# Loads of the experts' weights described in pieces of 4 KB in place of 16 and 8 KB

**Profiler page.** One profiled execution on the slowest core, in us unless ns is written; L12 is line 12 of the kernel. 1 busy time (PEld: TensorE's weight loads), 2 busy tenths in 40 slices (PEclk: granted clock), 3 DMA queues, 4 the chain that ended last, 5 costly groups with the idle time before them and its releaser, 6 DMA issues.

```text
span 788.1 us, 15922 instructions; the slowest of 8 cores (776.1 to 788.1 us)
## 1 busy us (share of the span) xinstructions
PE 670.3 (85%) x5691; PEld 453.6 (58%) x5736; DVE 334.5 (42%) x888; ACT 281.1 (36%) x482; POOL 242.3 (31%) x233
## 2 busy tenths in 40 slices
PE   2477799799897997997999876999999995899990
PEld 2254585575665765756666554665757663656650
DVE  4446578387586684874867631110101000213000
ACT  3272642534436316343241201333333330333430
POOL 1242403504425026044240223343342413331321
PEclk9998899899999899999999995999999998899995
DMA  9999999999999999999999889599989899695743
GB/s 201 222 207 149 177 147 110 145 138 99 147 134 147 149 104 154 109 102 164 89 140 229 166 248 293 146 210 212 244 191 255 186 265 264 137 251 95 117 59 65
DMA packets 43332, 131.35 MB, mean 167 GB/s; under 512 B 7008, under 2 KB 7392, under 8 KB 40432
## 3 DMA queue, kind: packets, MB, share of 16 engines
q0 software_dynamic: 30160, 68.22, 65.2%
q1 hardware_dynamic: 12656, 60.95, 26.9%
q10 hardware_dynamic: 432, 1.08, 0.4%
HBM read 137.16 MB, written 62.30 MB: 253 GB/s over the span
## 4 chain that ended last, share of the span: by engine, by line
PE 54%; DVE 13%; DMA 12%; issue 9%; POOL 6%; ACT 2%; DVEq 1%; SPq 0%; POOLq 0%; ACTq 0%
PE P L697 14%; PE P L713 12%; PE P L661 10%; PE P L617 4%; DMA out<-yb,idx 4%; DMA xr<-x 3%; PE P L502 3%; POOL rstd L1201 3%; POOL metad L1216 2%; DVE stt L763 2%; DVE pb L813 2%; DMA out<-yb,meta 2%; DVE u L843 2%; PE P L684 2%; DVE gate L846 2%
## 5 line engine op out<-in xcount | busy, mean ns | idle before, releaser
L697 PE MATMUL P<-xst,ew 128*128 128x288 bf16 x1024 | 136.4, 291 | 14.2 <-ACT yb L1152 13.0
L661 PE MATMUL P<-x2T,wgu_sb 128*128 128x256 bf16 x1024 | 126.8, 287 | 0.5 <-DVE xr L977 0.4
L697 PEld LDWEIGHTS P<-xst,ew 128*128 128x128 bf16 x1024 | 99.1, 99 | 42.7 <-issue 17.6
L1000 DVE COPY xst<-P 128x1024 bf16<-128x1024 bf16 (+1 forms) x40 | 25.5, 638 | 219.5 <-PE P L684 219.5
L661 PEld LDWEIGHTS P<-x2T,wgu_sb 128*128 128x128 bf16 x1024 | 104.2, 103 | 18.9 <-issue 1.1
L713 PE MATMUL P<-ew,hT 128*128 128x512 bf16 x496 | 109.7, 379 | 0.9 <-issue 0.2
L1201 POOL TENSOR_TENSOR rstd<-gtmp,mhalf 128x16 bf16<-128x16 f32 x16 | 46.7, 2920 | 169.2 <-DVE gtmp L824 169.1
L1132 ACT ACTIVATE hT<-P 128x288 bf16<-128x288 f32 x128 | 51.4, 411 | 106.5 <-PE P L697 106.5
L1246 POOL DMA_INDIRECT out<-yb,meta x32 | 50.3, 1571 | 112.0 <-ACT yb L1143 83.6
L713 PEld LDWEIGHTS P<-ew,hT 128*128 128x128 bf16 x512 | 50.1, 98 | 58.9
L1143 ACT ACTIVATE yb<-P,meta 128x512 f32<-128x512 f32 x64 | 43.7, 687 | 71.3 <-PE P L713 65.0
(11 more groups left out here) (136 smaller groups left out, 834.1 us busy)
## 6 DMA issues: line engine op xcount, KB each, us to landing
wbd<-we POOLq DMA_DIRECT2D x56, 512.0 KB, 48.8
ew<-wbd SPq DMA_DIRECT2D x14, 2048.0 KB, 20.0
xr<-x SPq DMA_DIRECT2D x16, 512.0 KB, 19.2
out<-xr SPq DMA_DIRECT2D x16, 512.0 KB, 16.2
stage<-w SPq DMA_DIRECT2D x8, 1024.0 KB, 27.6
wgu_sb<-wgu POOLq DMA_DIRECT2D x1, 4096.0 KB, 65.2
x2rd<-x SPq DMA_DIRECT2D x16, 256.0 KB, 14.3
w1a_sb<-w1a POOLq DMA_DIRECT2D x1, 2048.0 KB, 28.0
```

Source lines behind the costliest of these rows:

```text
L661: mm = e.matmul(bank[:, GT * j:GT * j + GT], wgu[:, 2048 * k + col:2048 * k + col + 128], x2T[g % 2][:, GT * k:GT * k + GT], start=(k == 0 ...
L697: mm = e.matmul(bank[:, 0:HC], ew[e_ % 3][:, 1024 * k + 128 * f_:1024 * k + 128 * f_ + 128], xst[e_ % 2][:, CAP * k + HC * c:CAP * k + HC ...
```

**Starting point.**

| what | of the profiled execution |
| --- | --- |
| its time; span of its slowest core (core 6) | 789.71 us; 788.1 us |
| spans of the 8 cores | 776.1 to 788.1 us |
| TensorE matmuls busy | 670.3 us (85%) |
| DMA moved | 131.35 MB, mean 167 GB/s |
| SyncE's queue (q1) | 12656 packets, 60.95 MB |
| GpSimd's queue (q0) | 30160 packets, 68.22 MB |
| loads `ew<-wbd`, median from issue to landing | 20.0 us (14 of 2048 KB) |
| loads `stage<-w`, median from issue to landing | 27.6 us (8 of 1024 KB) |
| adds `out<-yb,idx` and `out<-yb,meta`, median to landing | 17.2 and 8.9 us |
| last four loads of parts issued by; last cast of a part; first matmul of expert 7 | 692.1; 725.0; 737.1 us |

**Computes.**

```python
def reference(x, ...):                      # x: (8, 2048, 1024) float32
    x = x + attention(layernorm(x))         # retention with 16 heads, gate w1, output w2
    h = layernorm(x).reshape(-1, 1024)
    probs = softmax(h @ router_w)           # 8 experts
    topw, topi = top_k(probs, 2)            # each token goes to 2 of them
    for e in range(8):                      # 1024x1024 weights w1[e], w2[e]
        ye = silu(h @ w1[e]) @ w2[e]
        x += combine[:, e] * ye             # combine is 0 where e was not chosen
    gate, up = split(h @ shared_gate_up)
    x += sigmoid(h @ shared_gate_w) * ((silu(gate) * up) @ shared_down)
    return x
```

**Patch.** The pieces of two kinds of load.

In `ew`'s loads each partition's 16 KB in one row are now described as four pieces of 4 KB, and in `stage`'s loads each partition's 8 KB as two. Bytes, order, waits and semaphores are the same.

```diff
                 for w_ in range(2):
                     e.dma_start(out=ew[e_ % 3][:, 8192 * w_:8192 * w_ + 8192],
-                                in_=dwb[e_, :, 8192 * w_:8192 * w_ + 8192]).then_inc(s_ew[2 * e_ + w_], 16)
+                                in_=dwb[e_, :, 8192 * w_:8192 * w_ + 8192],
+                                max_dma_last_dim=4096).then_inc(s_ew[2 * e_ + w_], 16)
...
                 e.dma_start(out=stage[q % 4][:, :],
-                            in_=dw7[q // 4, :, 2048 * (q % 4):2048 * (q % 4) + 2048]).then_inc(s_stage[q % 4], 16)
+                            in_=dw7[q // 4, :, 2048 * (q % 4):2048 * (q % 4) + 2048],
+                            max_dma_last_dim=4096).then_inc(s_stage[q % 4], 16)
```

**Estimate beforehand.** Up to 450 us no change; behind that TensorE sets the time except at two places where it waits for small indirect transfers beside weight loads. Some 8 plus 5 us make 13, 12 left after shifts: 777 us, between 767 and 788.

**Effect.** Run time went down by 1.2%.

The kernel with the change takes 782.51 us (median of 10 runs) against 791.52 us of the kernel before in the same comparison (10 runs); the ratio is 0.988 with a 95% interval of 0.9845 to 0.9914. Ratios leave out slow runs, most of them with one die at a lower granted clock; of these 10 it was one, of 836.69 us. The profiled execution took 784.77 us, the span of its slowest core (core 1) is 783.1 us.

The account below looks back on a forecast made before the run.

Parts of the forecast that it names:

- The step on the wait at 655 us: Around 655 us TensorE waits for slow adds beside weight loads; some 8 of the 12.4 us lost come back.
- The step on scatter and gather between 456 and 481 us: Last scatter (10.93 us) and first gather (7.75 us) run beside expert 1's load; some 5 of 18.7 us come back.
- The way to the other side: Around 655 us engines are full, more packets cost time, expert 7's parts come late: 795 us; chance 0.07 slower by over 1%.

**Why the prediction was right, and which terms were not.**

**The time.** The forecast was 777 us between 767 and 788, and faster by over 1%; measured were 782.5 us and a ratio of 0.988 (0.9845 to 0.9914). Direction and range held; whether the gain is over 1% the interval leaves open. The gain was 9.0 us (791.52 less 782.51) where the sum had 13 and 12 were forecast. Of the sum's two terms one was too small and the other failed, so that the sum came as near as it did is partly luck.

**The main cause.** Weight loads in large pieces held up the small adds of the experts' rows into the output, which share the 16 DMA engines with them, and TensorE waited for these adds. Before, the experts' first matmuls waited 9.6 us on the mean core, and TensorE stood at a granted clock of 0.72 there on the slowest core; with 4 KB pieces the wait is 0 on all eight cores and the clock 1.00. From the first to the last first-matmul of the experts it takes 265.5 us before and 253.6 after, 11.9 less: 9.6 of it are the wait. Of the other 2.3 a part is the clock behind it, which on core 6 was still at 0.93 from 673 to 700 us. With bytes, order and waits unchanged, the last add of an expert landed in 23.8, 18.5, 15.3 and 14.1 us beside loads in pieces of 16, 8, 4 and 2 KB, and in 6 to 8 us beside none. The bytes are the same and the engines as full as before (share 1.01 against 1.02), so what changed is how soon the adds get their turn. In which order one engine served the two queues was not traced; it is inferred from these times.

The Trainium skill, on its page "DMA: Bandwidth & Descriptors", section "Queues, rings and completion order", says that each DMA engine goes round between the queues that have work, switching only at the end of a packet. The trace agrees, as far as the order of those four landing times goes, and as the loads land later in turn: the second half of the load for expert 6 in 24.4 us before and 28.0 after, the median part in 24.6 and 32.1.

**The step on the wait at 655 us.** In the 18 us from 655 TensorE worked 5.59 on the slowest core, and the forecast was that some 8 of the 12.4 lost come back. All came back; the term was too small. What it left out is that the wait was built up over two experts (counted from 0): the late adds of expert 3 push those of expert 4 into the time of the last expert's weights, its parts. With the parts' bytes cut to 1/16 and the experts' pieces left at 16 KB, expert 4's first add still went out 27.3 us after expert 3's last on core 6, where it is 21.5 when nothing holds it, but TensorE's wait was 0 on all cores and the experts' phase, from first to last first-matmul, 254.3 us. So late adds alone cost nothing. The parts' pieces alone cost a little: with 8 KB pieces for both loads expert 4's first add was on time on every core, and the wait was 1.7 us. Most of the 9.6 us needs both.

**The step on scatter and gather between 456 and 481 us.** The forecast was that 5 of the 18.7 us of the last scatter of the routing lists and the first gather of token rows come back, by the same turns beside the load for expert 1. This term failed. From the last scatter to the first expert's matmul the mean core took 22.6 us before (7.9 to the reading of the lists and 14.7 from there) and 20.7 after (5.6 and 15.1), but with 2 KB pieces it took 23.3, with 8 KB 23.4, in the kernel before once more 22.6, and with the experts' pieces left at 16 KB and the parts' bytes cut 20.8: it does not follow the size of the pieces. On the core that was read the scatter fell from 10.93 to 4.52 us, but so long a scatter stood on two of the eight cores (4.5 to 9.0 us on the others). And the gather had no large piece beside it. The packets of core 6 of the kernel before from 470 to 481 us:

```profile
DMA packets 913, 3.16 MB, mean 287 GB/s; under 512 B 142, under 2 KB 142, under 8 KB 913
```

All 913 are under 8 KB: the load for expert 1 was over, and what the gather met were stores of token rows, which the change leaves as they are.

**Where the rest of the gain went.** The mean core's span fell from 784.5 to 773.1 us in the two profiles, 11.4 us, but the slowest core's from 788.1 to 783.1. The time is the slowest core's, and after the change this is the core whose experts start last: core 1 began them at 493.9 us, the mean core at 484.4. That is one execution of each. Over the nine executions after that the ratio counts, the slowest core's span lies 5.4 us above the mean core's, and over 17 of the kernel before 7.2, so in general the gain isn't lost to the slowest core. Over all profiles the kernels with smaller pieces started the phase at 486.7 us on average (five profiles) and the kernel before at 483.9 (two). Less these 2.8 us, the 11.9 come to 9.1, near the 9.0 measured. Of the 2.8 us, 2.3 are there at the last matmul of the attention's gate already (410.2 against 407.9 us), before the first changed load is issued, so the loads cannot have caused that part. And with 4 KB pieces for the parts alone, where no changed load goes out before 615 us, the phase started at 487.0 too. Whether the later start is more than chance stays open.

**The way to the other side** was that four times the packets cost more for each byte and that expert 7's parts come late. The cost of a byte did not rise: 54.6 us of engine time for each MB in the stretch from 622 to 673 us before (56.1% of 16 times 51 us over 8.39 MB) and 53.2 after (50.9% over 7.81 MB). The parts did land later, 7.5 us in the median, but the last cast on core 6 began at 702.6 us where it had begun at 725.0, since they could be asked for earlier. VectorE waited for them, up to 8.3 us in all on core 4, and TensorE did not.

**Both places of the change count.** With 4 KB for the experts' loads alone the kernel took 0.9971 of the time before (0.9918 to 1.0024), with 4 KB for the parts alone 0.9927 (0.9887 to 0.9968). The explanation ahead of these runs put nearly all of the gain on the experts' loads, and that was wrong: loads that give way at 4 KB only move the collision to the next loads that do not. There the last add of expert 4 took 21.57 us beside the parts' 8 KB pieces, and the wait of 4.7 us came one expert later. Halving the experts' pieces to 8 KB, with the parts at 8 KB, left less of the wait (1.7 us, one profile each) than 4 KB for the experts alone, though the times of the two (0.9932 and 0.9971 of the time before) are not clearly apart.

**What to carry to other kernels.**

Where a small transfer that someone waits for shares the DMA engines with a bulk load that has time, look at the size of the load's pieces: cutting them gives the small transfer its turn sooner and cost TensorE nothing here, where the load had room. Cut all bulk loads of the stretch, since a load that gives way hands the collision to the next one that doesn't. And read a wait on all cores before summing it: the wait at 655 us stood on all eight and was won on all eight, the scatter of 11 us stood on two.

**What the runs showed of the hardware that was not expected.**

An expert's last add, 128 rows of 2 KB, landed 8.5 us later beside a bulk load in pieces of 16 KB than beside one of 4 KB (23.8 against 15.3), or 0.7 us for each KB of a piece. As an estimate from the profile, 8 rows on each of 16 engines and 0.053 us of engine time for each KB of a load make 0.43 us for each KB if each row waits for one piece. That is less than was measured, but the add also stands behind others in its own queue: of the 29.3 us that it took before on core 6, 24.1 had passed when the add ahead of it landed. For how many pieces one row waited is not shown.

Below 4 KB little is left: halving to 2 KB brought 1.2 us, where halving from 16 KB brought 5.3 and from 8 KB 3.2. The engine time for each MB did not rise from 16 and 8 KB down to 4 KB (54.6 and 53.2 us in the stretch from 622 to 673 us on core 6); with 2 KB it was 59.1 there (44.0% of 16 times 51 us over 6.07 MB).

More pieces also kept SyncE longer at issuing. The loads of the parts on core 6 (ns of an issue: least, median, most; first and last start), before and after:

```profile
L1337 SPq DMA_DIRECT2D stage<-w x8: 327/394/1226, 622.4 to 692.1; - x8
...
L1338 SPq DMA_DIRECT2D stage<-w x8: 367/438/10230, 614.7 to 672.8; - x8
```

On the eight cores the longest issue took 0.7 to 1.4 us before and 8.4 to 12.7 after, and up to 15.3 with 2 KB. No profile here shows TensorE waiting for it.
